# Another order of work in the cross attention and the feed-forward of an eight-core decoder kernel

## The diff under test

In the cross attention VectorE makes its first copy of a tile ahead of the inverse and of the mix of the tile before, takes the statistics of the tile before ahead of the fourth maxima, and spreads the two clips of a weight piece and the norms over the iteration. The roots of the layer norm go from ScalarE to GpSimd as powers of -1/2. The mean square that the feed-forward needs is no longer summed from the normalised x but worked out as variance times the square of the inverse deviation. The gate's norm row and the mask of live tokens are loaded at the fourth tile of the cross attention, into x_own, which is free then. In the feed-forward the turning of a product moves to the end of the iteration before, the down product has one bank in place of two, the input is turned into the other, and the order of work on each engine changes as the diff shows.

```diff
+class FeedForwardNorms:
+
+
+    def __init__(self, nc, scope, A, x_own):
+        self.gate, self.live = x_own[:, 0, :], x_own[:, 1, 0:TILES]
+        self.fetched = scope.enter_context(nc.semaphore("norms_in"))
+
+    def fetch(self, engine, A):
+
+        engine.dma_start(self.gate[:, :], A["gate_norm"].partition_broadcast(P)).then_inc(self.fetched, 16)
+        engine.dma_start(self.live[:, :], A["live"]).then_inc(self.fetched, 16)
...
@@ -441,12 +454,34 @@
                 pool.wait_ge(*mixed_did.now(t, "did"))
                 pool.tensor_tensor(x_tok[:, t, :], x_tok[:, t, :], mixed[:, :], ALU.add).then_inc(*res_did.step("did"))
 
+            def deviations(k):
+                some = slice(k * LN_TILES, (k + 1) * LN_TILES)
+                m_half = columns[:, V_MHALF:V_MHALF + 1].to_broadcast([P, LN_TILES])
+                pool.wait_ge(*stats_did.now((k + 1) * LN_TILES - 1, "moments"))
+                pool.tensor_scalar(variance[:, some].unsqueeze(2), all_moments[:, some, 1:2], 1.0, 1e-5, ALU.mult, ALU.add) \
+                    .then_inc(*pool_norm.step("variance"))
+                pool.wait_ge(*pool_norm.now(k, "variance"))
+                pool.tensor_tensor(rstd[:, some], variance[:, some], m_half, ALU.pow).then_inc(*pool_norm.step("rstd"))
+                pool.wait_ge(*pool_norm.now(k, "rstd"))
+                pool.tensor_tensor(part[:, some].unsqueeze(2), all_moments[:, some, 1:2], rstd[:, some].unsqueeze(2), ALU.mult) \
+                    .then_inc(*pool_norm.step("part"))
+                pool.wait_ge(*pool_norm.now(k, "part"))
+                pool.tensor_tensor(mean_square[:, some], part[:, some], rstd[:, some], ALU.mult).then_inc(*pool_norm.step("whole"))
+                pool.wait_ge(*pool_norm.now(k, "whole"))
+                pool.tensor_scalar(mean_square[:, some], mean_square[:, some], 1.0, 1e-5, ALU.mult, ALU.add) \
+                    .then_inc(*pool_norm.step("floor"))
+                pool.wait_ge(*pool_norm.now(k, "floor"))
+                pool.tensor_tensor(inv_rms[:, some], mean_square[:, some], m_half, ALU.pow).then_inc(*pool_norm.step("rms"))
+
             for t in range(2):
                 scaled_x(t)
             for t in range(TILES):
                 if has(t + 2):
                     scaled_x(t + 2)
+                if t % LN_TILES == 0 and t:
+                    deviations(t // LN_TILES - 1)
                 add(t)
+            deviations(TILES // LN_TILES - 1)
 
...
@@ -558,25 +593,6 @@
                 act.wait_ge(*act_sum.now(0, f"sum{n}"))
                 act.activation(w_tern[:, n, :], raw[:, n, :], ACT.Identity,
                                bias=columns[:, V_MROUND:V_MROUND + 1]).then_inc(*act_tern.step(f"ternary{n}"))
-
-            def deviations(k):
-                some = slice(k * LN_TILES, (k + 1) * LN_TILES)
-                act.wait_ge(*stats_did.now((k + 1) * LN_TILES - 1, "kept"))
-                act.activation(std[:, some].unsqueeze(2), all_moments[:, some, 1:2], ACT.Sqrt,
-                               bias=columns[:, V_LN_EPS:V_LN_EPS + 1]).then_inc(*act_norm.step("std"))
-
-            def square(k, j):
-                n = k * LN_TILES + j
-                act.wait_ge(*dve_norm.now(k, f"norm{j}"))
-                act.wait_ge(*(act_norm.now(k, f"square{j - 1}") if j else act_norm.before(k, f"square{LN_TILES - 1}")))
-                act.activation(squared[:, :], x_tok[:, n, :], ACT.Square, accum_out=square_sum[:, n:n + 1]) \
-                    .then_inc(*act_norm.step(f"square{j}"))
-
-            def root_mean_squares(k):
...
@@ -650,9 +648,7 @@
                 dve.wait_ge(*res_did.now(t, "did"))
                 dve.bn_stats(stats[:, :], x_tok[:, t, :]).then_inc(*stats_did.step("stats"))
                 dve.wait_ge(*stats_did.now(t, "stats"))
-                dve.bn_aggr(moments[:, :], stats[:, :]).then_inc(*stats_did.step("moments"))
-                dve.wait_ge(*stats_did.now(t, "moments"))
-                dve.tensor_copy(all_moments[:, t:t + 1, :], moments[:, :].unsqueeze(1)).then_inc(*stats_did.step("kept"))
+                dve.bn_aggr(all_moments[:, t, :], stats[:, :]).then_inc(*stats_did.step("moments"))
 
             def weight_means():
...
@@ -663,72 +659,65 @@
                     dve.wait_ge(*dve_tern.now(0, f"mean{k}"))
                     dve.reciprocal(w_scale[:, k:k + 1], w_mean[:, k:k + 1]).then_inc(*dve_tern.step(f"scale{k}"))
 
-            def clip_weights(n):
+            def clip_low(n):
                 k = int(n >= KT)
                 dve.wait_ge(*act_sum.now(0, f"sum{n}"))
                 dve.wait_ge(*dve_tern.now(0, f"scale{k}"))
                 dve.tensor_scalar(raw[:, n, :], raw[:, n, :], w_scale[:, k:k + 1], -1.0, ALU.mult, ALU.max) \
                     .then_inc(*dve_tern.step(f"low{n}"))
+
+            def clip_high(n):
                 dve.wait_ge(*dve_tern.now(0, f"low{n}"))
                 dve.tensor_scalar(raw[:, n, :], raw[:, n, :], 1.0, ROUND, ALU.min, ALU.add).then_inc(*dve_tern.step(f"high{n}"))
 
-            def inverse_deviations(k):
...
+                dve.wait_ge(*pool_norm.now(k, "rstd"))
                 dve.tensor_scalar(x_tok[:, n, :], x_tok[:, n, :], all_moments[:, n, 0:1], rstd[:, n:n + 1],
-                                  ALU.subtract, ALU.mult).then_inc(*dve_norm.step(f"norm{j}"))
+                                  ALU.subtract, ALU.mult)
 
             for t in range(-1, TILES):
+                k, step = divmod(t - LN_TILES - 1, LN_TILES)
+                clips = FIRST_LOW <= t < FIRST_LOW + N
                 if has(t + 1):
                     maxima(t + 1, 0)
                 if has(t):
+                    copy(t, 0)
                     inverses(t)
                 if has(t - 1):
                     normalised_mix(t - 1)
-                if has(t):
-                    copy(t, 0)
                 if has(t + 1):
                     maxima(t + 1, 1)
                 if has(t):
                     copy(t, 1)
+                if clips:
+                    clip_low(t - FIRST_LOW)
                 if has(t + 1):
                     maxima(t + 1, 2)
                 if has(t):
                     copy(t, 2)
+                if has(t - 1):
+                    statistics(t - 1)
                 if has(t + 1):
                     maxima(t + 1, 3)
                 if has(t):
                     if t == MEANS:
                         weight_means()
                     copy(t, 3)
-                if has(t - 1):
-                    statistics(t - 1)
-                if FIRST_LOW <= t < FIRST_LOW + N:
-                    clip_weights(t - FIRST_LOW)
-                k, step = divmod(t - LN_TILES - 2, LN_TILES)
-                if has(t) and k >= 0 and step == 0:
-                    inverse_deviations(k)
-                    for j in range(2):
-                        normalise(k, j)
-                elif has(t) and k >= 0 and step == 1:
-                    for j in range(2, LN_TILES):
-                        normalise(k, j)
+                if clips:
+                    clip_high(t - FIRST_LOW)
+                if k >= 0 and step < 3:
+                    normalise(k, step)
+                    if step == 2:
+                        normalise(k, 3)
             normalised_mix(TILES - 1)
             statistics(TILES - 1)
             last = TILES // LN_TILES - 1
-            inverse_deviations(last)
             for j in range(LN_TILES):
                 normalise(last, j)
-            dve.wait_ge(*act_norm.now(last, "rms"))
-            dve.reciprocal(inv_rms[:, :], rms[:, :])
...
@@ -799,15 +789,13 @@
 
         @block.sync
         def _(sp):
-            sp.dma_start(gate_norm[:, :], A["gate_norm"].partition_broadcast(P)).then_inc(norms_in, 16)
-            sp.dma_start(down_norm[:, :], A["down_norm"].partition_broadcast(P)).then_inc(norms_in, 16)
-            sp.dma_start(live[:, :], A["live"]).then_inc(norms_in, 16)
+            sp.dma_start(down_norm[:, :], A["down_norm"].partition_broadcast(P)).then_inc(down_in, 16)
 
...
@@ -843,18 +831,18 @@
                 pool.wait_ge(*group_did.now(g, "product"))
                 pool.tensor_scalar(shift[:, some], shift[:, some], -1.0, 0.0, ALU.mult, ALU.add).then_inc(*group_did.step("shift"))
 
-            for t in range(2):
-                quantised_input(t)
+            quantised_input(0)
+            pool.wait_ge(down_in, 16)
             for n in range(0, TILES + 3):
                 if has(n - 1):
                     weighted(n - 1, K - 1)
                     inverse_rms(n - 1)
                 if (n - 3) % GROUP == GROUP - 1 and has(n - 3):
                     deviations((n - 3) // GROUP)
+                if has(n + 1):
+                    quantised_input(n + 1)
                 if has(n):
                     weighted(n, 0)
-                if has(n + 2):
-                    quantised_input(n + 2)
                 if has(n):
                     weighted(n, 1)
...
@@ -898,9 +886,9 @@
             def down(t):
```

(113 more changed lines are left out.)

## What the kernel has to compute

```
x = _layernorm(x + _L0_attn_ref(...))
x = _layernorm(x + _L0_xattn_ref(x, ctx_2048, ctx_2048))   # stage "xa"
x = _layernorm(x + _L0_ffn_ref(x, gate_w, down_w, gate_norm_w, down_norm_w))   # stage "tf"
x = _layernorm(x + _L1_attn_ref(...))   # stage "da", then two more

def _L0_ffn_ref(x, gate_w, down_w, gate_norm_w, down_norm_w):   # HIDDEN 512, INTER 1408
    def bit_linear(x, w, g):
        xn = rms_norm(x, g)                     # x * rsqrt(mean(x * x) + 1e-5) * g
        xq = ste(xn, activation_quant(xn))      # to whole numbers of -128..127 by the row's maximum
        wq = ste(w, weight_quant(w))            # to -1, 0, 1 by the mean of abs(w)
        return xq @ wq.T
    gate, up = jnp.split(bit_linear(x, gate_w, gate_norm_w), 2, axis=-1)
    return bit_linear(gate * jax.nn.sigmoid(gate) * up, down_w, down_norm_w)
```

## Baseline

| what | value |
|---|---|
| times of 3 runs, us | 2051.16, 2153.36 (median), 2257.01 |
| profiled execution, us | 2052.49, span of its slowest core 2050.9, of the others 2044.3 and more |
| mean granted TensorE clock of the cores | 0.930 to 0.938 of full speed |
| busy, share of the span | PE 85%, DVE 54%, ACT 39%, POOL 30% |
| last statistics of the cross attention begin | 578.95 us |
| last inv_rms of the cross attention written | 585.58 us |
| first instruction of the feed-forward's own chain on VectorE begins | 592.84 us |
| first TensorE product of the feed-forward begins | 598.67 us |
| last sums of the feed-forward begin | 815.96 us |

### Its profile

How to read it: one execution, slowest core, us unless ns; L and a number is a source line. 1 busy time by engine, 2 the same in 40 slices (tenths; PEclk the granted TensorE clock), 3 DMA queues, 4 the chain that set the end, 5 groups by cost and what they waited for, 6 DMA issues and landing times. The chain is left out here.

```text
span 2050.9 us, 40203 instructions; the slowest of 8 cores (2044.3 to 2050.9 us)
## 1 busy us (share of the span) xinstructions
PE 1744.5 (85%) x12352; PEld 977.1 (48%) x12352; DVE 1110.6 (54%) x2419; ACT 806.7 (39%) x1665; POOL 615.9 (30%) x1325
## 2 busy tenths in 40 slices
PE   7999968888846776767999999999999999986874
PEld 3444434443323332424556556655655565554642
DVE  0543556667646664435655655665665566533126
ACT  1111116756646664423344444444443444433011
POOL 1201201110124443145434445544445554420000
PEclk9999999998878888888999999999999999987987
DMA  8000005110000000112122112112211211105700
GB/s 233 21 21 1 0 21 195 42 32 32 17 20 1 1 1 1 58 27 47 36 47 48 34 37 48 41 37 45 48 37 34 48 40 27 35 12 168 207 0 11
DMA packets 142943, 92.78 MB, mean 45 GB/s; under 512 B 110224, under 2 KB 119568, under 8 KB 141456
## 3 DMA queue, kind: packets, MB, share of 16 engines
q1 hardware_dynamic: 141008, 80.50, 15.3%
q10 hardware_dynamic: 1728, 9.71, 1.6%
HBM read 80.75 MB, written 8.91 MB: 44 GB/s over the span
## 5 line engine op out<-in xcount | busy, mean ns | idle before, releaser
L1420 PE MATMUL bank<-da_x_t,da_value_weights 128*128 128x512 f32 x512 | 260.7, 629 | 2.7 <-DVE da_conv L1966 2.7
L1405 PE MATMUL bank<-da_x_t,da_key_weights 128*128 128x512 f32 x512 | 252.7, 619 | 5.1 <-DVE da_conv_q L2040 2.6
L1892 POOL TENSOR_TENSOR da_outer_product<-da_blocks_inv,da_blocks_in 128x126 f32<-128x126 f32 (+22 forms) x496 | 174.9, 353 | 184.2 <-DMA da_blocks_in<-da_grams 115.4
L1896 POOL TENSOR_TENSOR da_blocks_inv<-da_blocks_inv,da_outer_product 128x126 f32<-128x126 f32 (+22 forms) x496 | 184.4, 372 | 75.1 <-POOL da_outer_product L1892 6.1
L1966 DVE SCALAR_TENSOR_TENSOR da_conv<-bank,da_taps,da_conv 128x511 f32<-128x511 f32 (+2 forms) x192 | 143.3, 746 | 22.0 <-ACT da_conv L1694 8.3
L1973 DVE SCALAR_TENSOR_TENSOR da_conv<-bank,da_taps,da_conv 128x511 f32<-128x511 f32 (+2 forms) x192 | 140.5, 745 | 14.0 <-DVE da_conv L1973 0.9
L1405 PEld LDWEIGHTS bank<-da_x_t,da_key_weights 128*128 128x128 f32 x512 | 89.0, 192 | 84.4 <-issue 80.5
L1865 POOL TENSOR_TENSOR da_roots<-da_eps_sums,columns 128x8 f32<-128x8 f32 x32 | 52.5, 1642 | 246.1 <-DVE da_eps_sums L1995 246.1
L1420 PEld LDWEIGHTS bank<-da_x_t,da_value_weights 128*128 128x128 f32 x512 | 87.3, 192 | 70.0 <-issue 61.1
L542 ACT ACTIVATE xa_probs<-bank,xa_neg_max 128x512 f32<-128x512 f32 x128 | 87.1, 685 | 77.6 <-DVE xa_neg_max L626 74.8
L2059 DVE SCALAR_TENSOR_TENSOR da_state<-da_state,da_decay_end,bank 128x128 f32<-128x128 f32 x192 | 57.8, 342 | 109.5 <-PE bank L1530 109.5
(11 more groups left out here) (352 smaller groups left out, 3468.7 us busy)
## 6 DMA issues: line engine op xcount, KB each, us to landing
da_key_weights<-qkvz_dram SPq DMA_DIRECT2D x16, 512.0 KB, 4.0
da_value_weights<-qkvz_dram SPq DMA_DIRECT2D x16, 512.0 KB, 4.1
da_blocks_in<-da_grams SPq DMA_DIRECT2D x32, 256.0 KB, 4.2
raw<-gate_t_dram ACTq DMA_DIRECT2D x4, 1408.0 KB, 15.2
x_tok<-x_dram SPq DMA_DIRECT2D x1, 4096.0 KB, 28.5
xa_ctx_tok<-ctx_dram SPq DMA_DIRECT2D x16, 256.0 KB, 2.9
xa_ctx_t<-ctx_tiles_dram SPq DMA_DIRECT2D x16, 256.0 KB, 2.7
da_grams<-x_tok SPq DMA_DIRECT2D x128, 32.0 KB, 1.6
```

What stands on the lines that cost most here:

```text
L1405: mm = pe.matmul(project_bank[s][:, :], key_weights[h % 2][:, K, c, :], x_t[:, c, b, :], start=c == 0, stop=c == KT - 1)
L1420: mm = pe.matmul(project_bank[s][:, :], value_weights[h % 2][:, V, c, :], x_t[:, c, b, :], start=c == 0, stop=c == KT - 1)
L1892: pool.tensor_tensor(product, blocks_inv[:, below, j:j + 1].to_broadcast(shape), blocks_in[:, j:j + 1, 0:j].to_broadcast(shape), ALU.mult) \
L1896: pool.tensor_tensor(blocks_inv[:, below, 0:j], blocks_inv[:, below, 0:j], product, ALU.subtract) \
```

## Expected

The prediction took the order in which engines hand tiles round as the bound, no engine being full. Cross attention 14, boundary 9 and feed-forward 29 us made 52 us off 2052: 2000 us, range 1975 to 2026.

## Measured

The kernel now needs 4.4% less time.

Median of four runs after: 1962.4 us (1959.5 to 2072.9), against 2102.6 us (2051.2 to 2257.0) of four runs before. Some executions of an eight-core program are disturbed on one die and some per cent longer, so the ratio is taken of the undisturbed ones: 0.956, 95% interval 0.953 to 0.959, some 90 us less. The profiled span falls from 2050.9 to 1960.1 us.

What follows compares the result with a forecast made beforehand.

Steps and rivals of the forecast that it cites:

- 52 us: Whole kernel: 14 us cross attention, 9 us boundary and 29 us feed-forward, off 2052 us, all in the serial path.
- Boundary: Between cross attention and feed-forward: norm row loaded long before, final squares and the root behind them gone; 9 us.
- some 2 were counted: Boundary: the final squares and the root behind them go, some 2 us of the 9 us.
- Cross attention: First copy ahead of inverse and mix, ScalarE without squares, roots and table loads: about 14 of 36 us of waits.
- the discount for clips and statistics: Cross attention: clips and statistics now come between maxima, so only about 14 of the 36 us were counted.
- Feed-forward: Feed-forward loop: 10.6 us a tile where sums came 12.4 us apart, 1.8 less, or 29 us over 16 tiles.
- the floor: Feed-forward: TensorE needs 154.1 / 16 = 9.6 us a tile; 10.6 us a tile was taken.
- the "about 2" us: Feed-forward: small dependent steps add about 2 us a tile to the 8.2 us that VectorE needs.
- rounding no longer waits behind a gate: Feed-forward: in the new order rounding is freed from waiting behind a gate; part of the 29 us, no own size.
- The way to the other side: VectorE's in-order queue becomes the new wait: feed-forward 1 us a tile more, cross attention loses 10 us, giving 2070 us.

## Looking back

### Why the direction was right and the size was not

The main cause of the 90 us is that two hand-over loops were broken: in the feed-forward (52.4 us), where tiles come 9.3 us apart and not 12.4 (45.8 us) and the loop fills sooner (6.6 us), and in the cross attention (34.4 us), where TensorE waits 2.7 us for VectorE's copy and not 30.6, and ScalarE has lost the squares and roots. The early norm row and the shorter tail give 8.0 us at the boundary. The forecast was 2000 us with a range of 1975 to 2026; the measured 1962 us lies below it. Faster was right, 52 us was not.

**Boundary: 9 us forecast, 8.0 measured.** From the last statistics to the first scaled input 13.9 us became 5.9. The wait of 7.3 us for the norm row is gone, but 0.97 us between the last inv_rms and the first scaled input remains. The tail from the last statistics to the last inv_rms gave 1.7 us where some 2 were counted (6.63 before, 4.93 after), because two powers of GpSimd on 128x4, 1.02 and 1.12 us, stand in it:

```profile
546.66 0.19 POOL L461 TENSOR_SCALAR xa_variance<-xa_all_moments 128x4 f32<-128x4 f32 x1 [1.24 <-DVE xa_all_moments L651]
547.00 1.02 POOL L464 TENSOR_TENSOR xa_rstd<-xa_variance,columns 128x4 f32<-128x4 f32 x1
548.13 1.92 DVE L676 TENSOR_SCALAR x_tok<-x_tok,xa_all_moments,xa_rstd 128x512 f32<-128x512 f32 x4 [1.63 <-POOL xa_rstd L464]
...
549.33 1.12 POOL L474 TENSOR_TENSOR inv_rms<-xa_mean_square,columns 128x4 f32<-128x4 f32 x1
```

**Cross attention: 14 us forecast, 34.4 measured.** The mechanism was named rightly, the copy held behind the inverse and the mix; the failed step is the discount for clips and statistics that "now come between maxima". Where a clip stood in the tile, the statistics of neighbouring tiles came 14.6 us apart in the changed kernel, 0.8 more than without a clip (five of the six; the sixth, with the means of the weights, took 18.2), and 16.9 to 19.2 with VectorE's old order. So the new places helped; the two runs told next leave about 7 us for them, as a difference of runs. The first copy moved alone took 16.1 us off this stretch. With VectorE's whole old order put back in the changed kernel the stretch was 23.3 us longer than in the changed kernel and still 11.1 shorter than in the kernel before, which is what the roots on GpSimd, the missing squares and one copy less on VectorE bring together; the forecast gave them no size of their own. Of these 11.1 us, 10.3 fall in the three tiles in which ScalarE had loaded tables for the roots. The forecast also counted waits alone, and the same matmuls took 9.0 us less at the higher clock (0.97, where it was 0.92).

**Feed-forward: 29 us forecast, 52.4 measured.** Two terms of the sum were too large, and the reason given was half of it. The forecast also counted the steady loop alone; the filling gave 6.6 us more.

The first is the floor. The forecast took 154.1 / 16 = 9.6 us of TensorE a tile as fixed and built 10.6 us on it. In the changed kernel TensorE is busy 140.13 / 16 = 8.8 us a tile, and the tiles come 9.3 apart, under that floor. The busy time before held matmuls at half clock. In the kernel before, one down product and its stretch read:

```profile
690.99 4.85 PE L903 MATMUL bank<-w_tern,tf_hq_t 128*128 128x512 bf16 x11 [4.08 <-DVE tf_hq_t L1048]
...
691.00:695.60 4.60, 4.60 (x11) 1.62 (x12) 1.09 (x4) 3.32 (x4) 1.14 (x2) 0.50 0.01 4
```

After a wait of 4.08 us the granted clock is 0.50, the 1.2 GHz level, and eleven matmuls take 4.85 us. In the changed kernel the same eleven, with no wait ahead of them:

```profile
636.39 2.54 PE L891 MATMUL bank<-w_tern,tf_hq_t 128*128 128x512 bf16 x11
```

The stretch's mean clock rises from 0.87 to 0.94, and its busy time falls by 14.6 us. The Trainium skill (TensorE: Matmul & The Clock Gate, "What's actually happening") says that the throttled clock is the default and that activity releases it; these rows agree. So the waits cost twice, in idle time and in the clock of matmuls after some of them.

The second is the "about 2" us for VectorE's small dependent steps on top of 8.2. The changed kernel's sums come 9.3 us apart while VectorE is busy 132.3 / 16 = 8.3 us a tile, so its gaps are 1.0 us and not 2.

**The reason given for the feed-forward's gain was half of it.** The forecast had it that down finds its copies ready when the product is turned an iteration ahead, and that "rounding no longer waits behind a gate" (VectorE now makes the scales for it ahead of a gate product), without saying which was worth what. Neither names ScalarE's order, on which the gain hung. With the early turning and VectorE's early copy put into the kernel before, the wait ahead of down fell from 47.9 to 5.3 us, a wait of 50.2 us for ScalarE's quantised product took its place, and the kernel stayed at 0.996 of the time (0.992 to 1.000). With ScalarE's order added (second silu ahead of both roundings, input rounded one tile ahead) the sums came 9.8 us apart, the ratio was 0.976 and the feed-forward 39.2 us shorter, though the scales that the rounding waits for still stood behind VectorE's first gate product. With the early turning and the early copy alone taken out of the changed kernel the sums came 12.4 us apart and it took 2008.8 us. The last 13.2 us, half a microsecond a tile (9.8 to 9.3) and 5.9 in the filling, came with what was left: VectorE's order (scales ahead of the first gate product, sums earlier) and TensorE's third gate piece ahead of the turned input. These were not tried apart.

**The way to the other side** was a new wait in VectorE's queue, with 1 us a tile more. It did not show; VectorE idled 11.3 us ahead of all sums, where it was 27.5.

### What to carry to other kernels

A wait in a pipelined loop is a sign of the loop, not its cause: follow it through every engine until it closes, since removing the named wait alone moved some 48 us one step upstream and left the time at 0.996 of what it was. Independent work that is ready should not stand in an in-order queue behind work that waits for another engine. When a busy time serves as a floor, read the clock inside it: matmuls behind a wait may run at half speed (4.85 us here for eleven that took 2.54 elsewhere), and removing the wait then gives more than the wait.

### What the runs showed of the hardware that was not expected

Some instructions of VectorE and GpSimd got longer where they met, and it was the later one that paid. The scaled input of the feed-forward (two SBUF inputs, 128x512) had a median of 743 ns in the changed kernel. It was 1115 ns in the kernel before with the product's early turning, its early copy and ScalarE's order put in, and 1330 in the changed kernel with the early turning and copy taken out. In the first of these two it starts within GpSimd's product:

```profile
642.62 1.00 POOL L821 TENSOR_TENSOR tf_hn<-tf_h,tf_down_norm 128x384 f32<-128x384 f32 x1 [1.85 <-DVE tf_h L1022]
642.99 1.18 DVE L1004 SCALAR_TENSOR_TENSOR tf_xn<-x_tok,inv_rms,tf_gate_norm 128x512 f32<-128x512 f32 x1
```

In the kernel before it starts 0.23 us ahead of the same product, in ten tiles of 16. There it keeps its 0.74 us, and GpSimd's product takes 1.38 us where it took 1.00 above:

```profile
645.89 0.74 DVE L1008 SCALAR_TENSOR_TENSOR tf_xn<-x_tok,inv_rms,tf_gate_norm 128x512 f32<-128x512 f32 x1
646.12 1.38 POOL L821 TENSOR_TENSOR tf_hn<-tf_h,tf_down_norm 128x384 f32<-128x384 f32 x1 [1.10 <-DVE tf_h L1026]
```

In the changed kernel the two meet for 0.17 us only, in nine tiles of 16, and the scaled input keeps its 0.74 us. So an order of work also sets how long the instructions are: 1.18 us and not 0.74 is 0.4 us a tile, which may be a part of the half microsecond between 9.8 and 9.3; no run shows it alone.

The first clip (128x2816, one tensor) took 1.69 us in the kernel before, where GpSimd had nothing under way, and in the changed kernel, where it starts within GpSimd's scaling of x, 2.18:

```profile
437.79 1.05 POOL L449 TENSOR_TENSOR xa_x_scaled<-x_tok,columns 128x512 f32<-128x512 f32 x1
438.14 2.18 DVE L666 TENSOR_SCALAR raw<-raw,xa_w_scale 128x2816 f32<-128x2816 f32 x1
```

The Trainium skill (GPSIMD Engine Reference, "1. Specifications") says that GpSimd shares its SBUF interfaces with VectorE, and that VectorE's instructions with two SBUF inputs or in a two-port mode contend with it. The scaled input agrees by its two inputs; that the clip ran in such a mode is likely, but no run here shows it.

The clock does not follow from the length of a wait alone: in the kernel before, two down products came behind waits of 3.02 us each, and took 4.00 and 2.53 us. The mean granted clock over the first was 0.62, over the second 1.00.

```profile
664.53 4.00 PE L903 MATMUL bank<-w_tern,tf_hq_t 128*128 128x512 bf16 x11 [3.02 <-DVE tf_hq_t L1048]
...
677.35 2.53 PE L903 MATMUL bank<-w_tern,tf_hq_t 128*128 128x512 bf16 x11 [3.02 <-DVE tf_hq_t L1048]
```
